# A graph layer's lift between two layers: one visit to TensorE instead of three

### What does this kernel compute?

```python
msg = x @ W + B
weights = where(adj < 1, exp(-(1/adj - 1)**2 / (2 * 0.5**2)), 0)
x1 = layernorm(x + weights @ msg)               # layer 0

h = proj(mobius_matvec(weight, x1, 1))          # needs |x1|, mx = x1 @ weight.T and |mx| of each row
h = proj(mobius_add(h, hyp_bias, 1))            # needs mx . hyp_bias of each row
x_tangent = logmap0(h, 1)
h = proj(expmap0(adj @ x_tangent, 1))
xt = relu(logmap0(h, 1))
out = layernorm(x1 + proj(expmap0(xt, 1)))      # layer 1
```

### What was edited?

The centring of a row's sums and the multiplication with the weight are both linear, and the normalising scale is one number for each row. The kernel after transposes the raw sums (with the identity) and multiplies them with weights that were centred once (`center @ w1_cols`), both in one visit at block 0. A column of 1/128 beside the weights gives each row's mean, which VectorE subtracts from the transposed sums. The scale is applied to the norms, to the bias product and to the final factor. The copy `x1_t` of the transposed row isn't made in the lift. The lift's steps on VectorE and ScalarE move to other blocks. The planner's model has one lift time of 2.0 us at block 0 in place of 0.9, 0.5 and 0.9 us at blocks 0, 5 and 6.

```diff
-PLACE, MX_SLACK, W_SLACK = 5.68, 0.0, 7.0
+PLACE, W_SLACK = 5.68, 7.0
...
-    lift = {0: 0.9, 5: 0.5, 6: 0.9}
+    lift = {0: 2.0}
...
-            if k % NB == 6:
-                start = max(start, ready + 0.7) + lift[6]
-                if start > ready + place + MX_SLACK:
-                    return False
-            start = max(start, ready) + product + (lift[k % NB] if k % NB in (0, 5) else 0.0)
+            start = max(start, ready) + product + lift.get(k % NB, 0.0)
...
-        w1c_sb = sb("w1c_sb", [P, P + 1])
+        w1c_raw = sb("w1c_raw", [P, P + 1])
+        w1c_sb = sb("w1c_sb", [P, P + 2])
...
+                v.memset(w1c_sb[:, P + 1:P + 2], 1.0 / P)
...
+            def folded():
+
+                dve.wait_ge(fold_done, 1)
+                v.tensor_copy(w1c_sb[:, 0:P + 1], mx_ps[:, 1, 0:P + 1]).then_inc(fold_ready, 1)
...
# VectorE's lift
-                if k == 4:
-                    dve.wait_ge(o_turned, i + 1)
-                    mark(v.tensor_copy(row[:, :, :], turned[:, :, :]))
                 if k == 5:
+                    dve.wait_ge(mx_done, i + 1)
+
+                    link(v.tensor_copy(s[:, 17:19, :].rearrange("p j (k t) -> p k t j", k=2), mx_out[:, :, :, P:P + 2]))
+                    mark(v.tensor_tensor(row[:, :, :], turned[:, :, :], wide(18), ALU.subtract))
+                if k == 6:
+                    mark(v.tensor_copy(mx[:, :, :].rearrange("p (k t) f -> p k t f", k=2), mx_out[:, :, :, 0:P]))
+                if k == 7:
                     after_mark()
                     mark(v.tensor_tensor(sq[:, :, :], row[:, :, :], row[:, :, :], ALU.mult))
-                if k == 6:
-                    after_mark()
-                    v.tensor_reduce(q(0), sq[:, :, :], AX, ALU.add).then_inc(var_ready, 1)
                 if k == 8:
+                    after_mark()
+                    v.tensor_reduce(q(4), sq[:, :, :], AX, ALU.add).then_inc(var_ready, 1)
+                if k == 9:
+                    mark(v.tensor_tensor(o_t[:, :, :], mx[:, :, :], mx[:, :, :], ALU.mult))
+                if k == 10:
+                    after_mark()
+                    mark(v.tensor_reduce(q(5), o_t[:, :, :], AX, ALU.add))
+                if k == 11:
                     dve.wait_ge(rstd_ready, i + 1)
...
-                if k == 13:
-                    dve.wait_ge(x1_turned, i + 1)
-                    v.tensor_copy(x1_t[:, :, :], turned[:, :, :]).then_inc(x1t_ready, 1)
-                if k == 15:
-                    dve.wait_ge(mx_done, i + 1)
-                    v.tensor_copy(s[:, 17, :].rearrange("p (k t) -> p k t", k=2), mx_out[:, :, :, P])
-                    mark(v.tensor_copy(mx[:, :, :].rearrange("p (k t) f -> p k t f", k=2), mx_out[:, :, :, 0:P]))
+                if k == 14:
+                    after_mark()
+                    link(v.tensor_tensor(q(30, 2), q(30, 2), q(3).to_broadcast([P, 2, T]), ALU.mult))
+                    v.tensor_scalar(q(4, 2), q(30, 2), MIN_NORM2, None, ALU.max).then_inc(norms_ready, 1)
+                    mark(v.tensor_tensor(q(17), q(17), q(3), ALU.mult))
...
-                if k == 31:
+                if k == 27:
                     after_mark()
                     hb_wide = hb[:, :].unsqueeze(1).to_broadcast([P, T, P])
                     v.tensor_tensor(mx[:, :, :], mx[:, :, :], wide(22), ALU.mult)
...
# TensorE's lift
                 if b == 0:
 
                     pe.wait_ge(o_ready, i + 1)
+                    if i == 0:
+                        pe.wait_ge(fold_ready, 1)
                     for t in range(T):
-                        last = mm(turned[:, t, :], o_t[:, t, :], center_sb[:, :], start=True, stop=True)
-                    last.then_inc(o_turned, 1)
-                if b == 5:
-
-                    pe.wait_ge(x1_ready, i + 1)
+                        nc.tensor.transpose(turned[:, t, :], o_t[:, t, :], eye_sb[:, :])
                     for t in range(T):
-                        last = nc.tensor.transpose(turned[:, t, :], row[:, t, :], eye_sb[:, :])
-                    last.then_inc(x1_turned, 1)
-                if b == 6:
-                    pe.wait_ge(x1t_ready, i + 1)
-                    for t in range(T):
-                        last = mm(mx_out[:, t // 2, t % 2, :], x1_t[:, t, :], w1c_sb[:, :], start=True, stop=True)
+                        last = mm(mx_out[:, t // 2, t % 2, :], o_t[:, t, :], w1c_sb[:, :], start=True, stop=True)
                     last.then_inc(mx_done, 1)
...
+            mm(mx_ps[:, 1, 0:P + 1], center_sb[:, :], w1c_raw[:, :], start=True, stop=True).then_inc(fold_done, 1)
```

More of the change, by code:

```diff
@@ L127 @@
 PRE_LINKS = 8
-LIFT_LINKS = 26
+LIFT_LINKS = 29
 def gnn_kernel(nc, x_cols, adj, w0, b0, w1, w1_cols, b1, eye, center, x1_dram, part_dram, out):
@@ L190, in gnn_kernel @@
         mx_ps = pb("mx_ps", [P, 2, BLK])
-        mx_out = mx_ps[:, :, 0:2 * (P + 1)].rearrange("p k (t f) -> p k t f", t=2)
+        mx_out = mx_ps[:, :, 0:2 * (P + 2)].rearrange("p k (t f) -> p k t f", t=2)
         small_loaded = sem("small_loaded")
@@ L234, in gnn_kernel @@
         o_ready = sem("o_ready")
-        o_turned = sem("o_turned")
         var_ready = sem("var_ready")
@@ L238, in gnn_kernel @@
         x1_ready = sem("x1_ready")
-        x1_turned = sem("x1_turned")
-        x1t_ready = sem("x1t_ready")
+        fold_done = sem("fold_done")
+        fold_ready = sem("fold_ready")
         mx_done = sem("mx_done")
@@ L311, in _ @@
                 if i == 0:
-                    for dst, src in ((w1_sb, w1), (w1c_sb[:, 0:P], w1_cols), (eye_sb[:, :], eye),
+                    for dst, src in ((w1_sb, w1), (w1c_raw[:, 0:P], w1_cols), (eye_sb[:, :], eye),
                                      (center_sb[:, :], center)):
@@ L433, in lift @@
             def lift(i, b):
-                if b == 4:
+                if b == 6:
                     act.wait_ge(var_ready, i + 1)
-                    chained(nc.scalar.activation(q(1), q(0), ACT.Ln, scale=1.0 / P, bias=LN_EPS), i * 2 + 3)
+                    chained(nc.scalar.activation(q(1), q(4), ACT.Ln, scale=1.0 / P, bias=LN_EPS), i * 2 + 3)
                     nc.scalar.activation(q(2), q(1), ACT.Exp, scale=-0.5).then_inc(rstd_ready, 1)
-                if b == 10:
+                if b == 8:
                     act.wait_ge(norms_ready, i + 1)
@@ L444, in lift @@
                     nc.scalar.activation(q(9), q(7), ACT.Exp, scale=-0.5).then_inc(roots_ready, 1)
-                if b == 11:
+                if b == 9:
                     act.wait_ge(clip_ready, i + 1)
@@ L449, in lift @@
                     nc.scalar.activation(q(14), q(11), ACT.Exp, scale=0.5).then_inc(art_ready, 1)
-                if b == 12:
+                if b == 10:
                     act.wait_ge(arg_ready, i + 1)
                     nc.scalar.activation(q(16), q(15), ACT.Exp, scale=-1.0).then_inc(tanh_ready, 1)
-                if b == 14:
+                if b == 12:
                     act.wait_ge(sum_ready, i + 1)
@@ L461, in lift @@
                     nc.scalar.activation(q(29), q(22), ACT.Ln).then_inc(sumroot_ready, 1)
-                if b == 15:
+                if b == 13:
                     act.wait_ge(sumclip_ready, i + 1)
@@ L590, in pre @@
                 dve.wait_ge(wb_done, 1)
-                v.tensor_copy(w1c_sb[:, P:P + 1], mx_ps[:, 0, 0:1]).then_inc(wb_ready, 1)
+                v.tensor_copy(w1c_raw[:, P:P + 1], mx_ps[:, 0, 0:1]).then_inc(wb_ready, 1)
             links(0, PRE_LINKS, pre)
@@ L636, in lift @@
                         ins.then_inc(part_ready, 1)
-                if k == 4:
-                    dve.wait_ge(o_turned, i + 1)
-                    mark(v.tensor_copy(row[:, :, :], turned[:, :, :]))
                 if k == 5:
+                    dve.wait_ge(mx_done, i + 1)
[4 more added lines that the diff above has]
+                if k == 7:
                     after_mark()
                     mark(v.tensor_tensor(sq[:, :, :], row[:, :, :], row[:, :, :], ALU.mult))
-                if k == 6:
+                if k == 8:
                     after_mark()
-                    v.tensor_reduce(q(0), sq[:, :, :], AX, ALU.add).then_inc(var_ready, 1)
-                if k == 8:
+                    v.tensor_reduce(q(4), sq[:, :, :], AX, ALU.add).then_inc(var_ready, 1)
[5 more added lines that the diff above has]
+                if k == 11:
                     dve.wait_ge(rstd_ready, i + 1)
-                    v.tensor_scalar(q(30), q(0), 1.0 / P, LN_EPS, ALU.mult, ALU.add)
+                    v.tensor_scalar(q(30), q(4), 1.0 / P, LN_EPS, ALU.mult, ALU.add)
                     mark(v.scalar_tensor_tensor(q(31), q(2), -0.5, q(2), ALU.mult, ALU.mult))
-                if k == 9:
+                if k == 12:
                     after_mark()
@@ L654, in lift @@
                     mark(v.scalar_tensor_tensor(q(3), q(30), 1.5, q(2), ALU.add, ALU.mult))
-                if k == 10:
+                if k == 13:
                     after_mark()
```

(37 more changed lines are left out.)

### What did one profiled run look like?

The page is one execution under the profiler, slowest core; times in us unless marked ns, Lnnn a source line. Parts: engine busy times, 40 slices in busy tenths (PEclk is TensorE's granted clock), DMA queues, the critical chain, the costliest instruction groups (busy, mean ns, idle before and its releaser), DMA issues.

```text
span 1950.2 us, 15165 instructions
## 1 busy us (share of the span) xinstructions
PE 1810.7 (93%) x4959; PEld 903.7 (46%) x4959; DVE 1692.3 (87%) x1903; ACT 1670.0 (86%) x1379; POOL 76.5 (4%) x126
## 2 busy tenths in 40 slices
PE   6877779798999898999999999999999999999995
PEld 3423324343444343444444444444444566666663
DVE  6998999999998999998989998999994687877787
ACT  8999999999999999999999999999992465555554
POOL 0000000000000000000000000000000000000001
PEclk9999989899999999999999999999999999999997
DMA  8555556676767666666666575666757999999993
GB/s 348 194 181 192 195 208 234 222 272 238 295 252 270 218 261 237 232 255 256 243 236 251 209 260 205 240 248 222 260 220 260 332 365 365 359 384 371 372 347 115
DMA packets 76063, 508.32 MB, mean 261 GB/s; under 512 B 9312, under 2 KB 10208, under 8 KB 18016
## 3 DMA queue, kind: packets, MB, share of 16 engines
q1 hardware_dynamic: 66240, 475.49, 65.4%
q0 software_dynamic: 9760, 31.99, 4.7%
HBM read 491.45 MB, written 15.99 MB: 260 GB/s over the span
## 4 chain that ended last, share of the span: by engine, by line
PE 43%; ACT 31%; DVE 13%; issue 12%; DMA 0%; SPq 0%; ACTq 0%; DVEq 0%; POOL 0%
PE acc L899 16%; ACT wt L418 10%; ACT wt L430 10%; ACT wt L424 8%; PE acc L993 7%; PE acc L928 7%; PE acc L940 3%; DVE wt L610 3%; PE acc L983 3%; DVE pair_lo L791 3%; PE acc L985 3%; PE acc L984 3%; DVE wt L604 2%; ACT pair_hi L494 1%; DMA pair<-in_adj 0%
## 5 line engine op out<-in xcount | busy, mean ns | idle before, releaser
L899 PE MATMUL acc<-wt,msg 128*128 128x512 f32 x2048 | 943.9, 609 | 97.3 <-DVE wt L610 97.3
L604 DVE SCALAR_TENSOR_TENSOR wt<-pair,wt 128x2048 f32<-128x2048 f32 x256 | 586.1, 2289 | 106.3 <-ACT wt L424 103.8
L899 PEld LDWEIGHTS acc<-wt,msg 128*128 128x128 f32 x2048 | 390.8, 195 | 602.4 <-issue 478.9
L610 DVE SCALAR_TENSOR_TENSOR wt<-pair,wt 128x2048 f32<-128x2048 f32 x256 | 584.7, 2284 | 0.0
L418 ACT ACTIVATE wt<-pair 128x2048 f32<-128x2048 f32 x256 | 485.3, 1896 | 9.3 <-PE acc L899 8.2
L424 ACT ACTIVATE wt<-wt 128x2048 f32<-128x2048 f32 x256 | 488.2, 1907 | 5.3
L430 ACT ACTIVATE wt<-wt 128x2048 f32<-128x2048 f32 x256 | 485.0, 1895 | 0.0
L791 DVE TENSOR_TENSOR pair_lo<-pair,pair_hi 128x1024 fp32r<-128x1024 f32 x174 | 210.1, 1219 | 76.7 <-ACT pair_hi L494 75.5
L928 PE MATMUL acc<-pair,tan 128*128 128x512 f32 x504 | 226.6, 592 | 0.0
L993 PE MATMUL acc<-pair,tan 128*128 128x512 f32 x440 | 196.2, 592 | 0.0
L494 ACT ACTIVATE pair_hi<-pair 128x1024 fp32r<-128x1024 f32 x174 | 174.8, 1048 | 16.3 <-PE acc L985 13.7
(11 more groups left out here) (156 smaller groups left out, 740.0 us busy)
## 6 DMA issues: line engine op xcount, KB each, us to landing
pair<-in_adj SPq DMA_DIRECT2D x398, 1024.0 KB, 5.6
other<-in_adj SPq DMA_DIRECT2D x51, 1024.0 KB, 6.9
early_sums<-part POOLq DMA_DIRECT2D x29, 256.0 KB, 5.5
part<-early_sums POOLq DMA_DIRECT2D x29, 256.0 KB, 6.7
x_in<-in_x_cols POOLq DMA_DIRECT2D x16, 256.0 KB, 5.8
tan<-in_x_cols SPq DMA_DIRECT2D x4, 1024.0 KB, 13.4
x_rows<-row POOLq DMA_DIRECT2D x16, 256.0 KB, 3.3
x_in<-x_rows POOLq DMA_DIRECT2D x16, 256.0 KB, 6.3
```

The costliest lines, as they stand in the source:

```text
L604: v.scalar_tensor_tensor(buf, pair[b % NA][:, :, :], 0.5, buf, ALU.subtract, ALU.mult).then_inc(z_ready, 1)
L610: v.scalar_tensor_tensor(buf, pair[b % NA][:, :, :], 1.0, buf, ALU.is_lt, ALU.mult).then_inc(w_ready, 1)
L899: last = mm(acc0[odd][:, :], msg[:, b, t, :], wt[b % NX][:, t, :], start=(b == 0 and t == 0), stop=(b == NB - 1 and t == T - 1))
```

### How fast was the old version?

| | before |
|---|---|
| time, median of 3 runs | 1951.65 us (1946.66 to 1954.22) |
| profiled execution, its own span | 1950.2 us |
| TensorE (PE) busy | 1810.7 us, 93% |
| VectorE (DVE) busy | 1692.3 us, 87% |
| ScalarE (ACT) busy | 1670.0 us, 86% |
| chain that ended last | PE 43%, ACT 31%, DVE 13%, issue 12% |
| HBM | 491.45 MB read, 15.99 MB written |

### What happened to the run time?

Change in run time: -0.95%.

| | before | after |
|---|---|---|
| median | 1950.0 us (1946.66 to 1954.22, 4 runs) | 1933.5 us (1933.19 to 1933.77, 4 runs) |
| profiled execution, its own span | 1950.2 us | 1931.4 us |
| HBM read | 491.45 MB | 492.50 MB |

The ratio of after to before is 0.9905, 95% interval 0.9893 to 0.9917: of 1950 us that is a gain of about 18.5 us, between 16 and 21; the two medians of the table differ by 16.5. The forecast was 1,941 us, a gain of 11. The measured time lies inside the range that was given, 1,931 to 1,951 us, near its lower end.

What follows compares the result with a forecast made beforehand. TensorE and ScalarE were taken to bound the kernel together until about 1,485 us, then TensorE the late blocks. Gains of 6 (two late blocks fewer), 4 (shorter waits) and 1 us (late lift) made 11: 1,941 us, between 1,931 and 1,951.

Steps and rivals of the forecast that it cites:

- VectorE is not the limit: VectorE in the lift: loses a 0.68 us copy per lift, gains a few 4-column operations, and does not bound the kernel.
- The rival that I named: Blocks 2 to 6 of a row: late masks make TensorE, then ScalarE, wait about 0.5 us more per row; 1,957 us.
- The time saved on TensorE: First stage: removed centring matmuls (16.9 us) and copy wait (4.7 us) count only where TensorE is full; 4 us gained.
- The plan: Planner: 116 early blocks where the old one took 114, so two late blocks fewer, about 6 us gained.
- the balance: First stage: about 16 us of remaining TensorE saving, less 7 us for the two added early blocks; 4 us counted.
- lift in the second stage: The lift inside the late stage, where TensorE is full: 1 us gained.

### Why the direction was right and the size was not

**The main cause, which the prediction missed.** Of a gain of about 18.5 us, some 13 come from a side effect of the change: the second part of the lift starts earlier, so VectorE writes a row's tangent rows behind the last mask of block 13, and no longer behind the last mask of the row. In the kernel before, with all its work and its three TensorE visits, bringing that part, on VectorE and ScalarE, forward by two half blocks gave 12.9 us (ratio 0.9934, 0.9918 to 0.9951). In the kernel after with the planner's constants of the kernel before ("the old plan" below; the new plan is that of the kernel after), putting the three VectorE operations that write the tangent rows back to the end of the row, and nothing else, cost 15.6 us (1932.0 to 1947.56 us).

**How it works.** In the timelines VectorE does its instructions in the order of the program, so about 2 us of tangent rows delay the first mask of the next row. In the kernel before that mask started 1.8 to 2.4 us after ScalarE's exponential from the third row on, in the kernel after 0.4 us. TensorE ran dry there, for 2.48 us at the boundary near 565 us, and its granted clock was 0.54 in the 3.43 us that followed, so the row's first block took 5.24 us. Then came the lift and the early blocks, TensorE ran late, and ScalarE waited for a free weight buffer: on the old plan 0.5 us in the first stage with the tangent rows early, 15.9 us with them last. The fall of the clock behind idle time agrees with the Trainium skill, "TensorE: Matmul & The Clock Gate", Part 1, which says that the default state is throttled and that activity releases it. The Trainium skill, "Perfetto Trace Analysis", Optimization Strategies, says to work on the engines that TensorE waits for; the 12.9 us from an earlier place of the lift's steps, with no TensorE work removed, agree.

**How much of it is the clock stays open.** In the kernel before, the row that began with a gap of 3.23 us and the full clock took 90.8 us, two that began with gaps of 2.48 and 3.23 us and the lower clock took 92.2 each, and a row of the kernel after takes 89.8. The trace has the lower clock at 4 of 15 row boundaries; at 1.4 us each that makes some 5 to 6 of the 13 us, an estimate from these rows. With the tangent rows last on the old plan the share looks larger: a row that began with a gap of 2.63 us and the full clock took 89.9 us, and the next, with 2.64 us and the lower clock, 91.9, though they differ in their number of early blocks too (1 and 4). No experiment changed the clock and left the gap.

**"VectorE is not the limit" was the step that failed.** I read it from VectorE's busy share, 87%, and costed only the copy that it loses; the moved steps stood in the sum with nothing. The runs showed about 13 us in that place. An engine that is busy 83.47 of 90 us in a window can still be 2 us late at one point of each row. Nor does the total of a wait show it: TensorE's layer 0 products waited 97.3 us in all for VectorE's masks before and 100.5 us in the faster kernel. The row that showed trouble was there: ScalarE waited 8.3 us in nine times for VectorE's sum of the variances, and I left it out. It would have misled as a term too. With the variances ready half a block earlier that wait was gone, ScalarE's wait for TensorE rose from 8.2 to 15.3 us, and the kernel gained nothing (ratio 1.0016). That both waits were signs of the same lateness is the likely reading. In the kernel before with the lift's second part earlier, ScalarE still waited 6.3 us for the variances, and the time fell by 12.9 us.

**The rival that I named didn't come true.** I feared that VectorE's full-width steps, close together in blocks 2 to 6, would delay the masks and make the kernel slower, 1,957 us. They do lie close together, but rows 3 to 9 (rows of 16 blocks, counted from 0) took 89.8 us from start to start after, against 91.1 before.

**The time saved on TensorE was right in kind and too small in my sum.** I gave it 4 us in the first stage beyond what the new early blocks use up, and said that it counts only in the later rows, because TensorE waited 97.3 us for VectorE in the first ones; 24.6 of these 97.3 us in fact lay after 460 us. Four centring matmuls per lift, put back with all else kept, cost 7.9 us on the old plan, 3.6 us on the new one and 16.0 us on the old one with the tangent rows last. Of the 7.9 us, 3.3 lay in rows 3 to 9, where the forecast had counted none. The price differs with what stands beside it, so the parts don't add up one by one; why it is smallest on the new plan wasn't isolated. From the kernel before, the tangent rows earlier give 12.9 us (1953.13 to 1940.25); the rest of the new lift brings it to 1932.0, some 8 us more (7 by the ratios).

**The plan: the count and the second stage were right, the balance wrong.** There are 116 early blocks in place of 114, and the second stage, that of the late blocks, is 5.5 us shorter for them, where I had 6. I had let the saved TensorE time pay for the two blocks. With the old plan in the new kernel the first stage was 7.2 us shorter and the whole 1932.0 us, against 1933.5 with the new plan. The two early blocks cost more than they bring: rows 11 to 13 take 92.1 to 92.5 us each with the new plan, 89.8 to 90.4 with the old one. Why just those rows, which have 29 early blocks in both plans, wasn't isolated.

**The sum.** I had 6 (plan) + 4 (first stage) + 1 (lift in the second stage) = 11 us. Measured in steps between runs: 13 (place of the tangent rows) + 8 (the rest of the lift, TensorE's time above all) - 1.5 (the plan) = 19.5 us, against a difference of medians of 16.5 and a ratio that says 18.5. The kernel before scatters by 8 us and its median differed by 3.5 between sets of runs, and these steps come from different sets, so the single terms hold to about 3 us. Of the second stage's 6.2 us the two blocks gave 5.5 (446.0 to 440.5 us), the lift 0.7. That the time still fell inside the forecast's range is in part luck: the range was 20 us wide, and the largest term of the gain wasn't in the sum.

### What carries over to other kernels?

Where a long side task is cut into steps between the blocks of a pipeline, ask which step stands just ahead of the point at which the tensor engine is empty: 2 us there cost 13 to 16, and moving the steps took no work away. Neither the engine's busy share nor the total of the waits shows such a step; the timeline at one boundary does. A wait in the list is a cause only if its time doesn't turn up under another name once it is taken away; try it before you count on it. When a change shortens a chain, look also at what its end no longer collides with, and check the planner's choice by itself: here the two extra early blocks lost 1.5 us.

### What did the runs show that I had not expected?

- At two row boundaries a gap of 2.48 and one of 3.23 us in TensorE's work were followed by 3.4 us with a granted clock of 0.54 and 0.55, and a block of 5.24 and 5.40 us in place of 3.70. The same gap didn't always do it: of two gaps of 3.23 us in the kernel before, one was followed by a block of 3.70 us. So a gap of a given length cost up to 1.7 us more in one row than in another. At the row boundaries where the gap was at most 1.78 us, in all ten traces, the first block took 3.6 to 3.7 us.
- The same added TensorE work of four matmuls per lift cost 3.6, 7.9 or 16.0 us, by what else stood at the row's start.
- The kernels with the tangent rows earlier vary less: 1940.16 to 1940.57 and 1933.19 to 1933.77 us, against 1946.66 to 1954.22 of the kernel before. In one set of 16 executions of the kernel before, the shortest, 1946.89 us, had a mean granted clock of 0.984, and the ten of 1953.15 us and over had 0.978 to 0.981; the kernel after had 0.982 to 0.985, and its times didn't follow. With the tangent rows last on the old plan, 7 of 15 row boundaries had the lower clock and the times lay close together too, 1946.73 to 1949.11 us. So the spread may come from the number of boundaries at which the clock falls; that wasn't tried.
